# A two-layer graph kernel: another order for the last second-pass chunks, and one load for all constants

## The chip, the cores and the metric

The kernel runs on one core of one Trainium2 chip. The metric is the device time of one execution in microseconds (us); lower is better. All arithmetic is float32.

## What is computed

N = 8192 nodes, D = 64 features. `adj` is an 8192 x 8192 float32 matrix (256 MB), `x` is 8192 x 64. Cut to what matters:

```python
def layer0(x, adj, weight):
    return (adj @ x) @ weight

def layer1(x, adj, W):
    a = adj + jnp.eye(n)
    deg = a.sum(axis=1)
    dinv = jnp.where(deg > 0, deg ** (-0.5), 0.0)
    return ((dinv[:, None] * a * dinv[None, :]) @ x) @ W

x = layernorm(x + layer0(x, adj, L0_gnn_weight))
x = layernorm(x + layer1(x, adj, L1_gnn_W))
```

The second layer needs the first layer's rows for every node before it can use a column of `adj`, so part of `adj` has to be read a second time.

## The kernel before

**Tiling.** The rows of `adj` are cut into 8 blocks of 1024 rows, and its columns into 32 chunks of 256 columns. One chunk of one block is one load of 1 MB into one of 19 slots of on-chip memory (`slots`). "Chunk c of block b" is the unit of all that follows. A use of a chunk for one layer is four matmul calls (`add`, line 365): two column tiles by two halves of the block's rows, with `y` (layer 1) or `z` (layer 2) as the stationary operand. In the records each call is two instructions, so one chunk for one layer is 8 records of line 370.

**Stages.** First three small loads bring the weights, the constants and the 128 x 128 identity (lines 318 to 320), and four loads bring x transposed. TensorE folds the weights with the constants (lines 337 to 345) and multiplies x with the result (line 358). Then comes the long stream of chunk uses.

**Order of the stream.** `make_plan` writes it out by hand before the kernel is built, as a list of steps: "use" (a chunk), "end" (the sums of one block and layer are complete) and "turn" (TensorE's part of ending a block). A use has a kind: "one" is layer 1 alone, "both" is both layers on one load, "kept" is layer 2 on a chunk that is still in its slot, and "again" is layer 2 on a chunk that is loaded a second time. There are 400 uses (144 one, 112 both, 60 kept, 84 again) and 340 loads. `stream` adds one use, and before it runs any step whose count in `uses_left` has run out. `place_loads` gives each load the slot that is free earliest, and the number of uses after which SP's queue may issue it (`after`). SP issues the loads in the order of the plan, each behind a wait on `chunk_used`.

**Ending a block.** `end` first lets an open `turn` go, then books a new one two uses later (`TURN_LAG = 2`). In between ScalarE copies the sums out of PSUM (line 444) as soon as the block's last use is done. At the turn TensorE waits for that copy and transposes it (line 383 for layer 2, line 389 for layer 1). For a final end of layer 2 VectorE and ScalarE then work through the layer norm in turn (lines 555 to 579), and ScalarE issues the store of the block (line 464). ScalarE does all this in the order of the turns, so the copy of the next block can't start before it has issued the store of the one before, which waits for VectorE's line 579.

**Sums.** There are three pairs of PSUM banks (`PAIRS = 3`). `place_sums` gives a block a pair at its first use and frees it at its layer-2 end; the next owner waits for the copy that freed it.

**The last stretch.** When block 7's first layer has ended (use 348), what is left is layer 2 on the last chunks of blocks 0 to 5 ("again", 12, 8, 8, 4, 8 and 4 chunks), and the kept chunks 28 to 31 of blocks 7 and 6. Block 7's layer-2 end is booked by lines 111 and 112, four uses after its kept chunks were done. The plan from use 348 on, by use number:

```
uses 348-353   again, block 0          (turn of block 7, layer 1, before use 350)
uses 354-361   kept, blocks 7 and 6    -> end of block 6 (after use 361)
uses 362-366   again, block 0          turn 6 before 365; end of block 7 before 367
use  367       again, block 0          -> turn 7, then end of block 0 (both before 368)
uses 368-375   again, block 1          turn 0 before 370; end of block 1 before 376
uses 376-383   again, block 2          turn 1 before 378; end of block 2 before 384
uses 384-387   again, block 3          turn 2 before 386; end of block 3 before 388
uses 388-395   again, block 4          turn 3 before 390; end of block 4 before 396
uses 396-399   again, block 5          turn 4 before 398; end and turn of block 5 after 399
```

Of the kernel before, what the change touches and what calls it, by code (L numbers as in the profile page):

```python
# [40 lines left out]
ALU = mybir.AluOpType  # L41
# [3 lines left out]
P = 128  # L45
# [15 lines left out]
def again_in(b, blocks):  # L61


    mixed_in = {blocks - 3: (0,), blocks - 2: (1, 2), blocks - 1: (3,)}
    if b < blocks:
        return [(t, range(t + 2, b)) for t in mixed_in.get(b, ())]
    by_then = {t: first for first, ts in mixed_in.items() for t in ts}
    return [(t, range(by_then.get(t, t + 2), blocks)) for t in range(blocks - 2)]


def make_plan(blocks, per_block):

    steps, turning = [], []
    uses_left = {}

    def chunks(j):
        return range(j * per_block, (j + 1) * per_block)

    def turn():
        if turning:
            steps.append(("turn", *turning.pop()))

    def end(layer, b, final):
        turn()
# [12 lines left out]
    def kept_of(b):  # L102

        def kept():
            for c in chunks(b):
                steps.append(("use", "kept", b, c))
            if b:
                for c in chunks(b):
                    steps.append(("use", "kept", b - 1, c))
                end(2, b - 1, b == blocks - 1)  # L110
            if b == blocks - 1:
                uses_left[lambda: end(2, b, True)] = 2 * TURN_LAG
        return kept

    for b in range(blocks):

        order = [*range(b - 1), *range(b + 2, blocks), b - 1, b + 1, b]
        mine = [(j, c) for j in order if 0 <= j < blocks for c in chunks(j)]
        again = [(t, c, c == chunks(js[-1])[-1])
                 for t, js in again_in(b, blocks) for j in js for c in chunks(j)]  # L120
        spread = len(mine) - 1 - AGAIN_FROM
        done = 0
        for n, (j, c) in enumerate(mine):
            stream("both" if j < b else "one", b, c)
            due = min(len(again), max(0, n + 1 - AGAIN_FROM) * len(again) // spread)
            for t, c_again, last in again[done:due]:
                stream("again", t, c_again)
                if last:
                    end(2, t, False)
            done = due  # L130
        end(1, b, False)
        uses_left[kept_of(b)] = KEPT_LAG
    for t, js in again_in(blocks, blocks):
        for j in js:
            for c in chunks(j):
                stream("again", t, c)
        end(2, t, True)
    turn()
    return steps
# [61 lines left out]
    return parts, pairs  # L201


def two_layers(nc, adj_chunks, xT_halves, weights, consts, identity, out):
    n_chunks = adj_chunks.shape[0]
    D = weights.shape[1] // 2
    N = 2 * xT_halves.shape[1]
    BLOCKS = N // BLOCK
    TILES = N // P
# [13 lines left out]
    with ExitStack() as ctx:  # L223
# [10 lines left out]
        slots = sb("slots", [P, SLOTS, CHUNK_TILES, BLOCK])  # L234

        xT = slots[:, SLOTS - X_SLOTS:SLOTS].rearrange("p s k i -> p (s k i)")
        ident = sb("ident", [P, P])
        from_agg = sb("from_agg", [P, 2 * D])

        y = sb("y", [P, TILES, D])  # L240
# [2 lines left out]
        g = sb("g", [P, TILES, D])  # L243
        dinv = sb("dinv", [P, TILES])
        agg_sb = sb("agg_sb", [P, COLS])
        mixed = sb("mixed", [P, BT, D])
        squares = sb("squares", [P, BT, D])


        early = mixed[:].rearrange("p t d -> p (t d)")  # L250
        w_sb, from_x = early[:, 0:2 * D], early[:, 2 * D:8 * D]
        early_too = squares[:].rearrange("p t d -> p (t d)")
        c_sb, w1c = early_too[:, 0:3 * D], early_too[:, 3 * D:4 * D]
        sums = sb("sums", [P, BT])
        stat = sb("stat", [P, 2 * BT])
        root = sb("root", [P, 2 * BT])
# [58 lines left out]

        @block.sync
        def _(sp):
            sp.dma_start(w_sb, weights).then_inc(weights_loaded, 16)
            sp.dma_start(c_sb, consts).then_inc(weights_loaded, 16)
            sp.dma_start(ident[:], identity).then_inc(weights_loaded, 16)  # L320
            for i in range(X_LOADS):
                part = slice(i * N // 2 // X_LOADS, (i + 1) * N // 2 // X_LOADS)
                sp.dma_start(xT[:, part], xT_halves[:, part]).then_inc(x_loaded[i], 16)
            waited = 0
            for b, c, s, _, after in loads:
                if after > waited:
                    sp.wait_ge(chunk_used, after)
                    waited = after
                sp.dma_start(slots[:, s], adj_chunks[b * CHUNKS + c]).then_inc(slot_loaded[s], 16)

        @block.tensor
        def _(pe):

            pe.wait_ge(weights_loaded, 48)
            for a in range(2):
                lo, hi = D * a, D * a + D
                pe.matmul(fold_ps[lo:hi, 0:D], w0T[lo:hi], cent[lo:hi], start=True, stop=True)
# [38 lines left out]
            def turn(layer, n):  # L376

                pe.wait_ge(agg_copied, n + 1)
                if n:
                    pe.wait_ge(rows_read, n)  # L380
                if layer == 2:
                    for q in range(HT):
                        mm = pe.transpose(turn_ps[:, 0, q * P:(q + 1) * P],  # L383
                                          agg_sb[:, q * P:(q + 1) * P], ident[:])
                    mm.then_inc(halves_turned, 2)
                    return
                for a in range(2):
                    for q in range(HT):
                        mm = pe.matmul(tiles_ps[:, a * HT + q, :],  # L389
                                       agg_sb[half(a), q * P:(q + 1) * P], from_agg[half(a), :],  # L390
                                       start=True, stop=True)
                    mm.then_inc(halves_turned, 1)
# [23 lines left out]
        @block.scalar  # L416
        def _(act):

            act.wait_ge(weights_loaded, 48)
            act.wait_ge(from_x_zero, 1)  # L420
            for a in range(2):
                nc.scalar.copy(from_x[half(a), (3 * a + 1) * D:(3 * a + 2) * D],
# [17 lines left out]
            for n, (layer, b, final) in enumerate(turns):  # L440
                act.wait_ge(chunk_used, uses_by_end[n])
                if n:
                    act.wait_ge(halves_turned, 2 * n)
                nc.scalar.copy(agg_sb[:], banks_ps[:, 2 * pairs[n] + layer - 1, :]  # L444
                               ).then_inc(agg_copied, 1)
                if layer == 1:
                    n_one += 1
                    act.wait_ge(rows_mixed, n_one)
                    nc.scalar.activation(squares[:], g[:, b * BT:(b + 1) * BT, :], ACT.Square  # L449
                                         ).then_inc(squared, 1)  # L450
                    act.wait_ge(stat_ready, n_one)
                    nc.scalar.activation(root[:], stat[:], ACT.Sqrt).then_inc(rooted, 1)
                if final:
                    n_final += 1
                    for a in range(2):
                        tiles = slice(a * HT, (a + 1) * HT)
                        act.wait_ge(halves_mixed, 2 * (n_final - 1) + a + 1)
                        nc.scalar.activation(squares[:, tiles], mixed[:, tiles], ACT.Square  # L458
                                             ).then_inc(halves_squared, 1)
                    act.wait_ge(sums_ready, 2 * n_final)  # L460
                    nc.scalar.activation(root[:, 0:BT], sums[:], ACT.Sqrt, scale=1.0 / D,  # L461
                                         bias=eps[:, 0:1]).then_inc(rooted, 1)
                    act.wait_ge(out_ready, n_final)
                    act.dma_start(out[b], g[:, b * BT:(b + 1) * BT, :]).then_inc(out_stored, 16)  # L464
# [3 lines left out]
        def _(dve):  # L468
# [49 lines left out]
            for n, (layer, b, final) in enumerate(turns):  # L518
                gb, zb, db = (t[:, b * BT:(b + 1) * BT] for t in (g, z, dinv))
                if layer == 1:  # L520
# [12 lines left out]
                    link(v.reduce_sum(sums[:], zb[:, :, 0:D - 1], AX_X))  # L533
                    link(v.tensor_scalar(zb[:, :, D - 1], sums[:], -1.0, None, ALU.mult))
                    dve.wait_ge(squared, n_one)
                    link(v.reduce_sum(sums[:], squares[:], AX_X))
                    v.tensor_scalar(stat[:, 0:BT], sums[:], 1.0 / D, EPS, ALU.mult, ALU.add
                                    ).then_inc(stat_ready, 1)
                    dve.wait_ge(rooted, n_one + n_final)
# [5 lines left out]

                    link(v.tensor_tensor(gb, gb, over_features(rb[:, 0:BT]), ALU.mult))
                    dve.wait_ge(z_ready, n_one)
                    link(v.tensor_tensor(mixed[:], zb, over_features(db), ALU.mult))  # L548
                    link(v.tensor_tensor(gb, mixed[:], gb, ALU.add))  # L549
                    continue  # L550

                for a in range(2):
# [18 lines left out]
                for a in range(2):  # L571
# [4 lines left out]
                link(v.tensor_scalar(stat[:, 0:BT], sums[:], 1.0 / D, EPS, ALU.mult, ALU.add))  # L576
                dve.wait_ge(rooted, n_one + n_final)
                inverse_root(BT)
                v.tensor_tensor(gb, mixed[:], over_features(rb[:, 0:BT]), ALU.mult  # L579
                                ).then_inc(out_ready, 1)  # L580
                dve.wait_ge(out_ready, n_final)

# [36 lines left out]
```

## Time and profile before

| what | value |
|---|---|
| time, median of 3 runs | 970.3 us (968.96 to 970.56) |
| the profiled execution's own time | 971.25 us |
| its span (first to last instruction) | 969.5 us |
| mean granted TensorE clock | 0.996 |
| loads and stores | 361.58 MB |

The profile is one execution. Its times are microseconds from the start of the span, unless marked ns. PE is TensorE's matmuls, PEld its weight loads, DVE is VectorE, ACT is ScalarE, SP is the engine that issues the loads; a q behind a name is its instruction queue. L370 is line 370. The columns of each view are explained where its rows stand, below.

### The profile page before, as it was taken

The numbers are of one execution on the slowest core, as the hardware profiler recorded it, in microseconds if no ns is written. First come the engines' busy times: TensorE is split into PE (matmuls) and PEld (weight loads), VectorE is DVE, ScalarE is ACT, GpSimd is POOL, SyncE is SP. The second block draws the span as 40 slices with busy tenths as digits, with TensorE's granted clock in tenths as the row PEclk, the third lists the DMA queues.
The fourth block names the chain that finished last, engine by engine and source line by source line (L and its number), as shares of the span: only waits on it lengthen the run. The fifth ranks groups of instructions, "written<-read, shape, count | busy, mean of one in ns | idle before, by whom it ended". The sixth has DMA issues, their size and how long they took to land.

```text
span 969.5 us, 9697 instructions
## 1 busy us (share of the span) xinstructions
PE 939.2 (97%) x4376; PEld 326.2 (34%) x4376; DVE 116.4 (12%) x321; ACT 41.9 (4%) x97; POOL 0.2 (0%) x4
## 2 busy tenths in 40 slices
PE   7997989999999999999999999999999999999996
PEld 4442323333333333333333333333333333333332
DVE  2100200200020011000200002000002000031333
ACT  2100000000000000000000000000000000000111
POOL 0000000000000000000000000000000000000000
PEclk9999999999999999999999999999999999999998
DMA  9999999999989978995899988999997999989992
GB/s 353 422 421 422 422 421 420 421 421 421 422 338 424 421 286 347 409 404 218 321 422 354 422 315 300 423 386 409 412 321 255 419 363 350 361 322 422 422 421 89
DMA packets 51161, 361.58 MB, mean 373 GB/s; under 512 B 5680, under 2 KB 6064, under 8 KB 7600
## 3 DMA queue, kind: packets, MB, share of 16 engines
q1 hardware_dynamic: 49968, 358.86, 92.1%
q10 hardware_dynamic: 1152, 2.10, 0.6%
q8 instruction: 34, 0.56, 0.2%
q14 instruction: 7, 0.06, 0.0%
HBM read 358.84 MB, written 2.10 MB: 372 GB/s over the span
## 4 chain that ended last, share of the span: by engine, by line
PE 85%; DMA 12%; DVE 1%; ACT 0%; issue 0%; SPq 0%; ACTq 0%; DVEq 0%
PE banks_ps L370 80%; DMA slots<-adj_chunks 12%; PE banks_ps L358 3%; PE banks_ps L389 1%; PE banks_ps L383 1%; DMA slots<-xT_halves 1%; DVE mixed L563 0%; DVE mixed L555 0%; DVE g L579 0%; ACT agg_sb L444 0%; DVE sums L574 0%; ACT squares L458 0%; ACT root L461 0%; ACTq L464 0%; DVE rs L481 0%
## 5 line engine op out<-in xcount | busy, mean ns | idle before, releaser
L370 PE MATMUL banks_ps<-slots,y 128*64 128x512 f32 x2048 | 468.2, 594 | 12.4 <-DMA slots<-adj_chunks 11.2
L370 PE MATMUL banks_ps<-slots,z 128*64 128x512 f32 x2048 | 464.9, 594 | 0.0
L370 PEld LDWEIGHTS banks_ps<-slots,y 128*64 128x64 f32 x2048 | 146.1, 137 | 302.4 <-issue 268.9
L370 PEld LDWEIGHTS banks_ps<-slots,z 128*64 128x64 f32 x2048 | 146.6, 137 | 290.0 <-issue 289.9
L555 DVE TENSOR_TENSOR mixed<-banks_ps,dinv 128x256 f32<-128x256 f32 x36 | 15.2, 423 | 491.8 <-PE banks_ps L383 491.5
L444 ACT COPY agg_sb<-banks_ps 128x512 f32<-128x512 f32 x26 | 15.2, 585 | 784.7 <-PE banks_ps L370 771.0
L524 DVE TENSOR_TENSOR g<-banks_ps,g 128x512 f32<-128x512 f32 x8 | 5.5, 692 | 324.4 <-PE banks_ps L389 324.4
L358 PE MATMUL banks_ps<-mixed,slots 128*128 128x384 f32 x64 | 24.4, 541 | 1.4 <-DMA slots<-xT_halves 1.4
L358 PEld LDWEIGHTS banks_ps<-mixed,slots 128*128 128x128 f32 x64 | 12.7, 209 | 12.6 <-DVE z L512 3.5
L383 PE MATMUL banks_ps<-ident,agg_sb 128*128 128x128 f32 x72 | 11.9, 288 | 4.9 <-ACT agg_sb L444 4.9
L389 PEld LDWEIGHTS banks_ps<-from_agg,agg_sb 64*128 64x128 f32 x128 | 12.1, 187 | 6.5 <-issue 6.5
L383 PEld LDWEIGHTS banks_ps<-ident,agg_sb 128*128 128x128 f32 x72 | 7.6, 140 | 19.7 <-issue 12.2
L389 PE MATMUL banks_ps<-from_agg,agg_sb 64*128 64x128 f32 x128 | 13.7, 285 | 0.0
L566 DVE TENSOR_TENSOR g<-mixed,g 128x256 f32<-128x256 f32 x20 | 8.5, 425 | 0.7
L458 ACT ACTIVATE squares<-mixed 128x256 f32<-128x256 f32 x16 | 6.7, 417 | 30.6 <-DVE mixed L563 30.6
L449 ACT ACTIVATE squares<-g 128x512 f32<-128x512 f32 x8 | 5.0, 630 | 65.3 <-DVE g L524 65.3
L563 DVE TENSOR_TENSOR mixed<-mixed,g 128x256 f32<-128x256 f32 x16 | 6.8, 425 | 0.6
L574 DVE TENSOR_REDUCE sums<-squares 128x4 f32<-128x256 f32 x16 | 6.7, 416 | 1.2 <-ACT squares L458 1.2
L544 DVE TENSOR_TENSOR z<-z,gain 128x512 f32<-128x512 f32 x8 | 5.5, 692 | 0.3
L548 DVE TENSOR_TENSOR mixed<-z,dinv 128x512 f32<-128x512 f32 x8 | 5.5, 692 | 0.3
L549 DVE TENSOR_TENSOR g<-mixed,g 128x512 f32<-128x512 f32 x8 | 5.5, 692 | 0.3
L579 DVE TENSOR_TENSOR g<-mixed,rb 128x512 f32<-128x512 f32 x8 | 5.5, 692 | 0.3
(48 smaller groups left out, 76.7 us busy)
## 6 DMA issues: line engine op xcount, KB each, us to landing
slots<-adj_chunks SPq DMA_DIRECT2D x340, 1024.0 KB, 11.0
slots<-xT_halves SPq DMA_DIRECT2D x4, 512.0 KB, 6.2
out<-g ACTq DMA_DIRECT2D x8, 256.0 KB, 7.4
squares<-consts SPq DMA_DIRECT2D x1, 96.0 KB, 2.2
mixed<-weights SPq DMA_DIRECT2D x1, 64.0 KB, 1.8
ident<-identity SPq DMA_DIRECT2D x1, 64.0 KB, 2.0
```

What stands on the lines that cost most here:

```text
L358: mm = pe.matmul(banks_ps[:, 2 * PAIRS - 2 + q % 2 * GROUP + k, 0:6 * D], xT[:, col:col + P], from_x, start=True, stop=True)
L370: mm = pe.matmul(banks_ps[half(a), 2 * pair + layer - 1, :], stationary[:, c * CHUNK_TILES + k, :], slots[:, s, k, COLS * a:COLS * a + COL ...
L383: mm = pe.transpose(turn_ps[:, 0, q * P:(q + 1) * P], agg_sb[:, q * P:(q + 1) * P], ident[:])
L389: mm = pe.matmul(tiles_ps[:, a * HT + q, :], agg_sb[half(a), q * P:(q + 1) * P], from_agg[half(a), :], start=True, stop=True)
L444: nc.scalar.copy(agg_sb[:], banks_ps[:, 2 * pairs[n] + layer - 1, :]).then_inc(agg_copied, 1)
L458: nc.scalar.activation(squares[:, tiles], mixed[:, tiles], ACT.Square).then_inc(halves_squared, 1)
L524: v.tensor_tensor(gb, tiles_ps[:, :, 0:D], gb, ALU.add).then_inc(rows_mixed, 1)
L544: v.tensor_tensor(zb, zb, over_features(gain[:]), ALU.mult).then_inc(z_ready, 1)
L555: scaled = v.tensor_tensor(mixed[:, tiles], rows_ps[:, a], over_features(db[:, tiles]), ALU.mult)
L563: v.tensor_tensor(mixed[:, tiles], mixed[:, tiles], gb[:, tiles], ALU.add).then_inc(halves_mixed, 1)
L566: link(v.tensor_tensor(gb[:, tiles], mixed[:, tiles], gb[:, tiles], ALU.add))
L574: v.reduce_sum(sums[:, tiles], squares[:, tiles], AX_X).then_inc(sums_ready, 1)
```

## The change

Two things. First, in `make_plan`, block 7's second-layer end is no longer booked by a count, and the last "again" uses run in the order of blocks 0, 5, 3, 4, 1, 2 instead of 0 to 5, with block 7's end put between the two halves of block 4's eight chunks. The uses 0 to 367, the number of loads, their slots and their `after` values stay what they were; from load 308 on another chunk of `adj` is fetched into the slot. Second, weights, constants and identity are joined by the host into one array `params` of 128 x 448, loaded by one instruction, and `mixed`, `squares` and `ident` become parts of one allocation `work` so that it has one place to land in. The bytes are the same (224 KB).

The plan from use 362 on becomes:

```
uses 362-367   again, block 0     turn 6 before 365; end of block 0 before 368
uses 368-371   again, block 5     turn 0 before 370; end of block 5 before 372
uses 372-375   again, block 3     turn 5 before 374; end of block 3 before 376
uses 376-379   again, block 4     turn 3 before 378; end of block 7 before 380
uses 380-383   again, block 4     turn 7 before 382; end of block 4 before 384
uses 384-391   again, block 1     turn 4 before 386; end of block 1 before 392
uses 392-399   again, block 2     turn 1 before 394; end and turn of block 2 after 399
```

```diff
@@ make_plan
                 end(2, b - 1, b == blocks - 1)
-            if b == blocks - 1:
-                uses_left[lambda: end(2, b, True)] = 2 * TURN_LAG
         return kept
...
-    for t, js in again_in(blocks, blocks):
-        for j in js:
+    left = dict(again_in(blocks, blocks))
+
+    order = [0, 5, 3, 4, 1, 2]
+    assert sorted(order) == sorted(left) and left[4] == range(blocks - 2, blocks)
+    for t in order:
+        for j in left[t]:
             for c in chunks(j):
                 stream("again", t, c)
+            if t == 4 and j == blocks - 2:
+                end(2, blocks - 1, True)
         end(2, t, True)
@@ two_layers
-        ident = sb("ident", [P, P])
+        work = sb("work", [P, 2 * BT * D + P])
+        ident = work[:, 2 * BT * D:]
...
-        mixed = sb("mixed", [P, BT, D])
-        squares = sb("squares", [P, BT, D])
...
+        mixed = work[:, 0:BT * D].rearrange("p (t d) -> p t d", d=D)
+        squares = work[:, BT * D:2 * BT * D].rearrange("p (t d) -> p t d", d=D)
...
+        from_x, w1c = work[:, 0:6 * D], work[:, 6 * D:7 * D]
+        params_sb = work[:, 2 * BT * D - 5 * D:]
+        w_sb, c_sb = params_sb[:, 0:2 * D], params_sb[:, 2 * D:5 * D]
...
-            sp.dma_start(w_sb, weights).then_inc(weights_loaded, 16)
-            sp.dma_start(c_sb, consts).then_inc(weights_loaded, 16)
-            sp.dma_start(ident[:], identity).then_inc(weights_loaded, 16)
+            sp.dma_start(params_sb, params).then_inc(weights_loaded, 16)
...
-            pe.wait_ge(weights_loaded, 48)
+            pe.wait_ge(weights_loaded, 16)
...
-            act.wait_ge(weights_loaded, 48)
+            act.wait_ge(weights_loaded, 16)
```

## Rows read from the trace of the kernel before

**Rows 1.** The page: engine busy time, and the chain that ended last.
```profile
PE 939.2 (97%) x4376; PEld 326.2 (34%) x4376; DVE 116.4 (12%) x321; ACT 41.9 (4%) x97; POOL 0.2 (0%) x4
PE 85%; DMA 12%; DVE 1%; ACT 0%; issue 0%; SPq 0%; ACTq 0%; DVEq 0%
```

**Rows 2.** Windows: stretch, busy time (count) by engine, then granted clock, DMA share, GB/s.
```profile
41.00:174.00 133.00, 122.23 (x556) 40.03 (x552) 7.19 (x19) 2.80 (x5) 0.00 (x0) 1.00 1.01 421
174.00:266.00 92.00, 91.58 (x436) 31.55 (x436) 8.89 (x23) 2.52 (x5) 0.00 (x0) 1.00 1.01 421
266.00:860.00 594.00, 594.00 (x2816) 203.82 (x2814) 50.72 (x130) 12.42 (x24) 0.00 (x0) 1.00 0.92 361
860.00:949.10 89.10, 86.42 (x408) 29.94 (x406) 31.30 (x93) 11.17 (x26) 0.00 (x0) 0.98 0.99 408
```

**Rows 3.** Timeline of PE: start, duration, what, count, [idle before it <- releaser].
```profile
171.93 1.94 PE L370 MATMUL banks_ps<-slots,y 128*64 128x512 f32 x8 [0.56 <-DMA slots<-adj_chunks]
174.42 1.94 PE L370 MATMUL banks_ps<-slots,y 128*64 128x512 f32 x8 [0.55 <-DMA slots<-adj_chunks]
176.19 1.89 PE L370 MATMUL banks_ps<-slots,z 128*64 128x512 f32 x8
```

**Rows 4.** Timeline of the start: SP's queue, and two of TensorE's beginnings.
```profile
0.73 0.38 SPq L318 DMA_DIRECT2D mixed<-weights  x1
...
2.10 1.85 SPq L323 DMA_DIRECT2D slots<-xT_halves  x4
...
3.66 0.49 PE L337 MATMUL banks_ps<-squares,mixed 64*64 64x64 f32 x4 [3.66 <-DMA ident<-identity]
...
32.90 7.52 PE L370 MATMUL banks_ps<-slots,y 128*64 128x512 f32 x34 [1.22 <-issue]
```

**Rows 5.** The page, DMA issues: size of one in KB, median us from issue to landing.
```profile
squares<-consts SPq DMA_DIRECT2D x1, 96.0 KB, 2.2
mixed<-weights SPq DMA_DIRECT2D x1, 64.0 KB, 1.8
```

**Rows 6.** Windows (columns as in Rows 2) of the first microseconds.
```profile
4.00:5.00 1.00, 0.36 (x8) 0.17 (x4) 0.48 (x3) 0.57 (x3) 0.00 (x0) 1.00 0.80 188
10.00:20.00 10.00, 10.00 (x28) 5.33 (x27) 3.25 (x9) 3.42 (x12) 0.00 (x0) 1.00 1.01 426
```

**Rows 7.** Timeline of TensorE: the turns of blocks 6, 7 and 0.
```profile
889.74 0.66 PE L383 MATMUL banks_ps<-ident,agg_sb 128*128 128x128 f32 x4
...
896.19 0.66 PE L383 MATMUL banks_ps<-ident,agg_sb 128*128 128x128 f32 x4 [0.50 <-ACT agg_sb L444]
...
902.61 0.72 PE L383 MATMUL banks_ps<-ident,agg_sb 128*128 128x128 f32 x4 [2.18 <-ACT agg_sb L444]
```

**Rows 8.** Windows (columns as in Rows 2) after the turn of block 0.
```profile
903.30:906.60 3.30, 3.30 (x9) 0.96 (x10) 2.68 (x8) 1.14 (x3) 0.00 (x0) 0.52 1.01 420
906.60:908.00 1.40, 1.40 (x10) 0.52 (x8) 1.24 (x5) 0.00 (x0) 0.00 (x0) 1.00 1.04 432
```

**Rows 9.** Timeline of TensorE: the turns of blocks 1, 2, 3 and 4.
```profile
918.73 0.66 PE L383 MATMUL banks_ps<-ident,agg_sb 128*128 128x128 f32 x4
...
933.20 0.66 PE L383 MATMUL banks_ps<-ident,agg_sb 128*128 128x128 f32 x4
...
940.80 0.66 PE L383 MATMUL banks_ps<-ident,agg_sb 128*128 128x128 f32 x4
...
955.27 0.66 PE L383 MATMUL banks_ps<-ident,agg_sb 128*128 128x128 f32 x4
```

**Rows 10.** Timeline: ScalarE's copies for blocks 2 and 5, and TensorE's last uses.
```profile
929.88 0.58 ACT L444 COPY agg_sb<-banks_ps 128x512 f32<-128x512 f32 x1 [7.47 <-PE banks_ps L370]
...
955.86 3.65 PE L370 MATMUL banks_ps<-slots,z 128*64 128x512 f32 x16
...
961.05 0.58 ACT L444 COPY agg_sb<-banks_ps 128x512 f32<-128x512 f32 x1 [2.10 <-DVE g L579]
```

**Rows 11.** Windows (columns as in Rows 2) around the last landing of a chunk.
```profile
948.00:950.00 2.00, 2.00 (x12) 0.59 (x10) 0.00 (x0) 0.00 (x0) 0.00 (x0) 1.00 0.55 221
```

More of the change, by code:

```diff
@@ L201, in place_sums, with two_layers @@
     return parts, pairs
-def two_layers(nc, adj_chunks, xT_halves, weights, consts, identity, out):
+def two_layers(nc, adj_chunks, xT_halves, params, out):
     n_chunks = adj_chunks.shape[0]
-    D = weights.shape[1] // 2
+    D = out.shape[3]
     N = 2 * xT_halves.shape[1]
@@ L245, in two_layers @@
         agg_sb = sb("agg_sb", [P, COLS])
-        mixed = sb("mixed", [P, BT, D])
-        squares = sb("squares", [P, BT, D])
[L250 to L253, printed above, removed]
+        mixed = work[:, 0:BT * D].rearrange("p (t d) -> p t d", d=D)
[3 more added lines that the diff above has]
+        w_sb, c_sb = params_sb[:, 0:2 * D], params_sb[:, 2 * D:5 * D]
         sums = sb("sums", [P, BT])
@@ L383, in turn @@
                         mm = pe.transpose(turn_ps[:, 0, q * P:(q + 1) * P],
-                                          agg_sb[:, q * P:(q + 1) * P], ident[:])
+                                          agg_sb[:, q * P:(q + 1) * P], ident)
                     mm.then_inc(halves_turned, 2)
@@ L448, in _ @@
                     act.wait_ge(rows_mixed, n_one)
-                    nc.scalar.activation(squares[:], g[:, b * BT:(b + 1) * BT, :], ACT.Square
+                    nc.scalar.activation(squares, g[:, b * BT:(b + 1) * BT, :], ACT.Square
                                          ).then_inc(squared, 1)
@@ L535, in _ @@
                     dve.wait_ge(squared, n_one)
-                    link(v.reduce_sum(sums[:], squares[:], AX_X))
+                    link(v.reduce_sum(sums[:], squares, AX_X))
                     v.tensor_scalar(stat[:, 0:BT], sums[:], 1.0 / D, EPS, ALU.mult, ALU.add
@@ L547, in _ @@
                     dve.wait_ge(z_ready, n_one)
-                    link(v.tensor_tensor(mixed[:], zb, over_features(db), ALU.mult))
-                    link(v.tensor_tensor(gb, mixed[:], gb, ALU.add))
+                    link(v.tensor_tensor(mixed, zb, over_features(db), ALU.mult))
+                    link(v.tensor_tensor(gb, mixed, gb, ALU.add))
                     continue
@@ L578, in _ @@
                 inverse_root(BT)
-                v.tensor_tensor(gb, mixed[:], over_features(rb[:, 0:BT]), ALU.mult
+                v.tensor_tensor(gb, mixed, over_features(rb[:, 0:BT]), ALU.mult
                                 ).then_inc(out_ready, 1)
@@ L599 @@
     w0, w1 = np.asarray(L0_gnn_weight), np.asarray(L1_gnn_W)
-    weights = both_halves(np.concatenate([w0.T, w1.T], axis=1))
     expand = np.eye(D, dtype=np.float32)
@@ L606 @@
     cent = ident - np.float32(1.0 / D)
-    consts = both_halves(np.concatenate([cent, expand, expand.T], axis=1))
+    params = np.concatenate([
+        both_halves(np.concatenate([w0.T, w1.T, cent, expand, expand.T], axis=1)),
+        np.eye(P, dtype=np.float32)], axis=1)
     arrays = {"adj_chunks": adj_chunks, "xT_halves": np.ascontiguousarray(xT_halves),
-              "weights": weights, "consts": consts, "identity": np.eye(P, dtype=np.float32)}
+              "params": params}
     nc = bacc.Bacc("TRN2", target_bir_lowering=False, num_devices=1)
```

## The prediction

> **What bounds the kernel now.** I read the page first. TensorE is busy for 97% of the span, and the chain that ended last is PE 85% and DMA 12% [rows 1]. That says who, but not where, so the second view is the table of windows by stage [rows 2]. The reader is to see two kinds of stage in it. From 41 to 174 us the loads run at 421 GB/s with a DMA share of 1.01, and PE has gaps: 122.2 of 133 us busy. From 266 to 860 us PE is busy without a gap and the loads drop to 361 GB/s. So the loads set the pace first and TensorE sets it later. The timeline shows the handover [rows 3]: two chunks start 2.49 us apart (171.93, 174.42), each after a wait of 0.55 us for its load, and the next start, 176.19, has none. From 174 to 266 us PE lacks 92.00 - 91.58 = 0.42 us in all, from 266 to 860 nothing [rows 2]. The place of TensorE's whole later schedule is thus fixed by when the load stream began, and its length by the number of uses.
>
> The third view is the last stretch, from 860 us on: PE is busy for 86.4 of 89.1 us, at clock 0.98 instead of 1.00 [rows 2]. That is where the order is changed. The turns show what is missing [rows 7]: those of blocks 7 and 0 waited 0.50 and 2.18 us for ScalarE's copy, that of block 6 waited for nothing.
>
> **A ruler for the last stretch.** The turns of blocks 1, 2, 3 and 4 [rows 9] wait for nothing. Between 918.73 and 933.20, and again between 940.80 and 955.27, lie 8 uses and one turn: 14.47 us. Between 933.20 and 940.80 lie 4 uses and one turn: 7.60 us. So a use costs (14.47 - 7.60) / 4 = 1.7175 us and a turn 7.60 - 4 x 1.7175 = 0.73 us.
>
> **Part 1: ends further apart.** Before, the turns of blocks 6, 7 and 0 stand at uses 365, 368 and 370. From the first to the third (889.74 to 902.61, [rows 7]) took 12.87 us. Five uses and two turns are 5 x 1.7175 + 2 x 0.73 = 10.05 us. The stall is 2.82 us. It comes from ScalarE's order: the copy of the next block stands behind the store of the one before. The distance of two turns that this chain limits is 6.45 us and 6.42 us in the two cases. After the change the turns of blocks 0, 5, 3, 7 and 4 are 4 uses and a turn apart, 7.60 us. The chain needs 6.45 us, so it has 1.15 us of air each time, and its air doesn't shrink from one end to the next, because each chain starts at its turn and the turns are on time. The spacing of 4 uses is already in the trace: the turn at 940.80 came 7.60 us after the one before, without a wait [rows 9]. From turn 6 to turn 0 are 5 uses and one turn, 9.32 us, also over 6.45. Term: -2.82 us. From below it can't be more than the stall; from above, if one such distance missed by a little, it could be some tenths less.
>
> **Part 2: the clock behind the stall.** After that stall the granted clock was 0.52 from 903.3 to 906.6 us, that is mostly the lower of its two levels, 1.2 instead of 2.4 GHz, and 1.00 again right after [rows 8]. Before it fell, PE had stood still twice within 13 us. The price by the ruler: turn 0 to turn 1 took 918.73 - 902.61 = 16.12 us, where 8 uses and a turn take 14.47. That is 1.65 us. With no stall I take it as gone: -1.65 us. It could stay in whole (0) if something else lowered the clock. The runs shown scatter by 1.6 us (968.96 to 970.56), so it may be that not every execution pays it.
>
> **Part 3: the last end.** Before, block 5 has only 4 uses, so its sums are ready while ScalarE is still held by block 4. The copy started at 961.05, behind DVE's L579 [rows 10]. TensorE's last use was over at 955.27 + 0.73 + 2 x 1.7175 = 959.44 by the ruler (the records give 955.86 + 3.65 = 959.51). A copy that waits for nothing else starts 0.12 us after its block's last use: block 2's began at 929.88, and 933.20 - 2 x 1.7175 = 929.76. So it could have begun at 959.56, and 1.49 us was lost. After the change the last block has 8 uses; the turn ahead is 6 uses, 10.3 us, earlier, and its chain of some 6 us is long over. Term: -1.49 us. What follows the copy (8.45 us to the end of the span) is the same work for another block. Bounds: 0 to -1.6; the row is direct, so I take it whole.
>
> **Part 4: one load in place of three.** Today SP issues the first small load at 0.73 and the first quarter of x at 2.10 [rows 4], with the two other small loads between. The issues run ahead of the landings (64 KB took 1.8 us, 96 KB 2.2 us to land, [rows 5]), so the latencies overlap and only the issuing is on the way. One issue takes (2.10 - 0.73) / 3 = 0.46 us of the queue, so the x loads, and every chunk behind them in the same queue, are issued 2 x 0.46 = 0.91 us earlier. The joined 224 KB need 0.54 us at 421 GB/s, 0.08 us more than the gap to the next issue, which leaves 0.83 us. This carries to the end: the load stream has no hole until the handover at 174 us [rows 2, 3], and TensorE's schedule hangs on it. The bounds are wide, since the trace has no load of this size at the start. From 4 to 5 us the engines moved only 188 GB/s at a share of 0.80, against 426 later [rows 6]. If that slow beginning hangs on time and not on progress, 0.91 us more of it is worth 0.91 x 188 / 426 = 0.40 us. If it is due to the small pieces ahead and goes with them, up to two microseconds of it at 188 for 426 would be saved as well, 1.1 us, so 2.0 in all. I take -0.83, by the queue's rows. Below nothing (a loss) is not plausible: the bytes are equal and one queue carries them. The fold of the weights waits for the last small load until 3.66 us; one of 224 KB issued at 0.73 lands, by the 2.2 us of 96 KB plus 0.3 us for 128 KB more at 421 GB/s, near 3.2 us. Even a microsecond later would be hidden: TensorE starts on chunks at 32.90 with no wait for a load [rows 4], with several landed, and meets the load stream's pace only later.
>
> The Trainium skill, "DMA: Bandwidth & Descriptors", section "Anatomy of one DMA", gives each DMA a fixed cost of about 2.0 us, and its "Rules for kernel authors" say to coalesce small transfers. Read as a saving of two fixed costs this would be an estimated 4 us, and the time about 960 us. The same page's section "Issuing engines are not separate DMA queues" calls issue time usually small beside the DMA. The rows above show overlapped latencies, so this trace speaks for the issue time alone.
>
> **Added waits.** Block 7's pair of banks stays taken for some 13 uses longer, so blocks 5, 3 and 4 share the other two. Block 3's first use (372) waits for the copy of block 0 (ended before 368), block 4's (376) for that of block 5 (ended before 372). By the chain of 6.45 us each copy is done before its block's turn, two uses earlier than needed: 3.4 us of air. Behind such a wait all of TensorE's queue would stand, so it would show. SP's queue keeps its `after` values and is moved past nothing. ScalarE's queue has the same eight stores in another order.
>
> **What is late next.** The load stream. The last chunk lands at about 949.05 (221 GB/s in 948 to 950 is half a window at full rate, [rows 11]). After the change it lands at about 948.2, and its use would start at 959.44 - 0.83 - 4.47 - 1.72 = 952.4. 4.2 us of air remain.
>
> **The sum.** 0.83 + 2.82 + 1.65 + 1.49 = 6.79 us. The profiled execution took 971.25 us (span 969.5), so it would take 964.5, with a span of 962.7. It lies 0.95 us above the median of the runs; from the median, 970.3 - 6.8 = 963.5 us.
>
> **Rivals.**
> A. The clock still falls once in the last stretch. For: the fall came only after the second, longer wait, and what started it isn't shown. Against: in the 594 us without idle time it was 1.00 [rows 2]. Time: 963.5 + 1.65 = 965.2. Chance 7%.
> B. The start gives nothing: the first microseconds are bound by something that the order of issues doesn't move. For: 188 GB/s there. Against: queue order. Time: 964.3. Chance 6%.
> C. The last stretch becomes bound by loads. It decides only from a last landing 4.2 us later than reckoned; 10 us late, four loads, would give 963.5 + 5.8 = 969.3, no difference that can be told. Against: count and release points of the loads are unchanged. Chance 4%.
> D. Slower: the ends 4 uses apart don't fit. If the chain ran over 7.60 us, TensorE would stand at each of four turns (5, 3, 7, 4), and each standstill might cost the clock as the one in rows 8 did. With a wait of 0.6 us each: 4 x (0.6 + 1.65) = 9.0 us, 972.5. It decides from a chain of 8.1 us against the 6.45 measured. Chance 3%.
> E. The latencies of two small loads lie on the path, not their issues: 1.8 + 2.2 = 4.0 us [rows 5] in place of 0.83 gives 960.3 us. Against: x is issued at 2.10, before the first small load has landed (0.73 + 1.8 = 2.53). This is what the coalescing rule named above would do here. Chance 1%.
>
> **Numbers.** A measurement of this kernel can tell about 0.2% (1.9 us) from no change. My case has 79%, at 963.5 us. The range takes in the start's bounds (1.2 below, 0.4 above), rival A's 1.65 and a half microsecond of scatter: 961.8 to 966.0. Faster: 79 + 7 + 6 + 1 = 93%. Same: 4%. Slower: 3%.
>
> **What would show it.** Right: x issued near 1.2 us, the handover near 173.6, no wait of line 383 on line 444 before the last one, clock 1.00 from 860 us to the last use, the last copy starting 0.1 us after it, near 954.3. Wrong: a wait at use 372 or 376 for a copy, a wait for a load after 920 us, or a first x load that lands no earlier than before.

## The result

| | before | after |
|---|---|---|
| time, median | 970.04 us (4 runs, 968.96 to 970.56) | 964.68 us (4 runs, 963.84 to 964.89) |
| profiled execution | 971.25 us | 964.78 us |
| its span | 969.5 us | 963.0 us |

The ratio of after to before is 0.9942, with a 95% interval of 0.993 to 0.9955: the change makes the kernel 0.6% faster. The prediction was 963.5 us in a range of 961.8 to 966.0; the measured median lies in it, 1.2 us above the forecast. The span was forecast at 962.7 and is 963.0; part of that closeness is luck, since the start of the load stream, which both spans contain, scatters by 1 us from execution to execution (see the table of the experiments).

The page of after, first the busy time and the chain that ended last (they answer to [rows 1]), then the new load (it answers to [rows 5]):

```profile
PE 937.9 (97%) x4376; PEld 326.2 (34%) x4376; DVE 116.5 (12%) x321; ACT 42.0 (4%) x97; POOL 0.2 (0%) x4
PE 87%; DMA 12%; DVE 1%; issue 0%; ACT 0%; DVEq 0%
...
work<-params SPq DMA_DIRECT2D x1, 224.0 KB, 2.5
```

PE is busy for 1.3 us less than before with the same 4376 matmuls: a stretch at the lower clock is gone. The timeline of TensorE in after: the turns of blocks 6, 0, 5, 3, 7, 4 and 1, the last six uses, and the turn of block 2, the last ([rows 7], [rows 9] and [rows 10] of before):

```profile
889.23 0.66 PE L385 MATMUL banks_ps<-work,agg_sb 128*128 128x128 f32 x4
...
898.55 0.66 PE L385 MATMUL banks_ps<-work,agg_sb 128*128 128x128 f32 x4
...
906.15 0.66 PE L385 MATMUL banks_ps<-work,agg_sb 128*128 128x128 f32 x4
...
913.76 0.66 PE L385 MATMUL banks_ps<-work,agg_sb 128*128 128x128 f32 x4
...
921.36 0.66 PE L385 MATMUL banks_ps<-work,agg_sb 128*128 128x128 f32 x4
...
928.97 0.66 PE L385 MATMUL banks_ps<-work,agg_sb 128*128 128x128 f32 x4
...
943.44 0.66 PE L385 MATMUL banks_ps<-work,agg_sb 128*128 128x128 f32 x4
944.02 10.52 PE L372 MATMUL banks_ps<-slots,z 128*64 128x512 f32 x48
955.23 0.66 PE L385 MATMUL banks_ps<-work,agg_sb 128*128 128x128 f32 x4 [0.69 <-ACT agg_sb L446]
```

Only the last turn has a bracket: it waits 0.69 us for the copy of sums that TensorE has just finished. None of the turns before it waited. Their distances are 9.32 us (5 uses and a turn), four times 7.60 or 7.61, and 14.47. ScalarE's rows show how much air was left, and the last copy:

```profile
904.33 0.59 ACT L446 COPY agg_sb<-banks_ps 128x512 f32<-128x512 f32 x1 [2.10 <-DVE g L581]
...
954.59 0.59 ACT L446 COPY agg_sb<-banks_ps 128x512 f32<-128x512 f32 x1 [7.47 <-PE banks_ps L372]
```

The first copy still waits for line 581 of the block before, yet is over at 904.92, 1.23 us before the turn at 906.15. The last one waits for TensorE and for nothing else, where block 5's waited for DVE [rows 10]. The window of after (columns as in [rows 2]) over the last stretch, which takes in the place where the stall was:

```profile
860.00:948.00 88.00, 88.00 (x426) 30.82 (x424) 34.07 (x103) 12.92 (x30) 0.00 (x0) 1.00 1.00 410
```

PE has no idle time in 88 us, at clock 1.00. At the start, the issue of x came earlier, but the handover from loads to TensorE ([rows 3], [rows 4]) by less:

```profile
0.73 0.38 SPq L322 DMA_DIRECT2D work<-params  x1
...
1.17 1.84 SPq L325 DMA_DIRECT2D slots<-xT_halves  x4
...
3.30 0.49 PE L339 MATMUL banks_ps<-work 64*64 64x64 f32 x4 [3.30 <-DMA work<-params]
...
173.91 1.94 PE L372 MATMUL banks_ps<-slots,y 128*64 128x512 f32 x8 [0.54 <-DMA slots<-adj_chunks]
175.68 1.89 PE L372 MATMUL banks_ps<-slots,z 128*64 128x512 f32 x8
```

x is issued 0.93 us earlier (2.10 to 1.17), and the last wait for a load ends 0.51 us earlier (174.42 to 173.91). But in the first 10 us the DMA engines of after moved no more than those of before. The windows (columns as in [rows 2]), before and after:

```profile
0.00:10.00 10.00, 4.08 (x20) 2.53 (x21) 1.82 (x9) 2.20 (x6) 0.20 (x4) 1.00 0.74 250
```

```profile
0.00:10.00 10.00, 5.01 (x22) 3.12 (x23) 1.83 (x9) 2.84 (x9) 0.20 (x4) 1.00 0.78 241
```

### The profile page after: what moved, and what is told of

The parts are those of the page before. It is cut to its first block, busy times and chain, and to the rows that moved or that the text cites. A ratio compares the mean times of both kernels' runs of the same rounds, so it can differ in the third digit from the quotient of the medians.

```text
span 963.0 us, 9695 instructions
## 1 busy us (share of the span) xinstructions
PE 937.9 (97%) x4376; PEld 326.2 (34%) x4376; DVE 116.5 (12%) x321; ACT 42.0 (4%) x97; POOL 0.2 (0%) x4
## 4 chain that ended last, share of the span: by engine, by line
PE 87%; DMA 12%; DVE 1%; issue 0%; ACT 0%; DVEq 0%
PE banks_ps L372 82%; DMA slots<-adj_chunks 11%; PE banks_ps L360 3%; PE banks_ps L391 1%; PE banks_ps L385 1%; DMA work<-params 0%; DVE work L565 0%; DVE work L557 0%; DVE g L581 0%; ACT agg_sb L446 0%; PE banks_ps L339 0%; PE banks_ps L345 0%; DVE work L504 0%; DVE work L500 0%; DVE sums L576 0%
## 5 line engine op out<-in xcount | busy, mean ns | idle before, releaser
L557 DVE TENSOR_TENSOR work<-banks_ps,dinv 128x256 f32<-128x256 f32 x36 | 15.2, 423 | 485.8 <-PE banks_ps L385 485.5
L360 PE MATMUL banks_ps<-work,slots 128*128 128x384 f32 x64 | 24.9, 552 | 0.8 <-DVE from_agg L506 0.8
L360 PEld LDWEIGHTS banks_ps<-work,slots 128*128 128x128 f32 x64 | 13.0, 213 | 12.3 <-issue 3.6
L385 PEld LDWEIGHTS banks_ps<-work,agg_sb 128*128 128x128 f32 x72 | 7.5, 140 | 15.4 <-issue 13.8
L385 PE MATMUL banks_ps<-work,agg_sb 128*128 128x128 f32 x72 | 11.8, 287 | 0.7 <-ACT agg_sb L446 0.7
L568 DVE TENSOR_TENSOR g<-work,g 128x256 f32<-128x256 f32 x20 | 8.5, 425 | 0.7
L460 ACT ACTIVATE work<-work 128x256 f32<-128x256 f32 x16 | 6.7, 418 | 31.4 <-DVE work L565 31.4
L565 DVE TENSOR_TENSOR work<-work,g 128x256 f32<-128x256 f32 x16 | 6.8, 425 | 0.6
L576 DVE TENSOR_REDUCE sums<-work 128x4 f32<-128x256 f32 x16 | 6.7, 416 | 1.2 <-ACT work L460 1.2
L551 DVE TENSOR_TENSOR g<-work,g 128x512 f32<-128x512 f32 x8 | 5.5, 692 | 0.3
```

The source lines that it names most:

```text
L360: mm = pe.matmul(banks_ps[:, 2 * PAIRS - 2 + q % 2 * GROUP + k, 0:6 * D], xT[:, col:col + P], from_x, start=True, stop=True)
L385: mm = pe.transpose(turn_ps[:, 0, q * P:(q + 1) * P], agg_sb[:, q * P:(q + 1) * P], ident)
L557: scaled = v.tensor_tensor(mixed[:, tiles], rows_ps[:, a], over_features(db[:, tiles]), ALU.mult)
L565: v.tensor_tensor(mixed[:, tiles], mixed[:, tiles], gb[:, tiles], ALU.add).then_inc(halves_mixed, 1)
L568: link(v.tensor_tensor(gb[:, tiles], mixed[:, tiles], gb[:, tiles], ALU.add))
L576: v.reduce_sum(sums[:, tiles], squares[:, tiles], AX_X).then_inc(sums_ready, 1)
```

## The experiments

Two numbers are read from each profile: the handover, that is the start of the last row of PE that waits for a load, and the span less the handover. The first tells of the start of the kernel, the second of the order of its end, with the scatter of the start taken out. Both, and the rate of the DMA engines in the first 10 us, are those of the one profiled execution. The times are medians of all executions of a kernel; e1 to e4 were measured together, so were e5, e6, e7 and e9, and so were e8, e10, e11 and e12.

| kernel | handover | span | span less handover | GB/s, 0 to 10 us | median time (runs) |
|---|---|---|---|---|---|
| before | 174.42 | 969.5 | 795.1 | 250 | 970.04 (4) |
| e2: one load, old order | 173.62 | 968.7 | 795.1 | 261 | 970.57 (10) |
| e3: e2, 8 uses last | 174.10 | 967.7 | 793.6 | 257 | 967.89 (10) |
| e4: after, blocks in the order 0 to 5 | 174.32 | 964.9 | 790.6 | 250 | 966.27 (4) |
| after | 173.91 | 963.0 | 789.1 | 241 | 964.68 (4) |
| e1: three loads, new order | 173.77 | 962.9 | 789.1 | 243 | 964.61 (4) |
| e5: after, one gap of 2 uses | 173.33 | 964.7 | 791.4 | 271 | 967.80 (10) |
| e6: after, one gap of 3 uses | 173.74 | 963.4 | 789.7 | 273 | 965.08 (4) |
| e9: after, seven small loads | 175.69 | 964.8 | 789.1 | 171 | 966.41 (6) |
| e7, e10: after, two chunks before x | 172.51, 173.55 | 961.6, 962.6 | 789.1, 789.1 | 291, 281 | 963.39 (1), 963.29 (4) |
| e12: after, one chunk before x | 172.95 | 962.0 | 789.1 | 282 | 963.38 (4) |
| e8: after, x contiguous | 172.00 | 961.1 | 789.1 | 301 | 963.40 (4) |
| e11: e10 and e8 | 171.89 | 961.0 | 789.1 | 311 | 962.64 (4) |

**e1, the order alone.** `make_plan` of after in the kernel before.

> The kernel before with the new order alone; the three small loads stay. My theory: the stall (2.82 us), the lower clock behind it (1.65) and the late last copy (1.49) are the order's, so the profiled span falls by 5.96 us from 969.5 to 963.5, while the handover from the load stream to TensorE stays at 174.4 us. Rival (the gain of the change is partly from the joined load, or the start differs from execution to execution by as much as the 0.51 us seen): the handover is near 173.9 although three loads are there.

The end is after's to 0.1 us, and the time (964.58 to 964.69) is after's. The rival has a point too. This kernel has three loads, and its x is issued late, but its handover stands where those with one load do:

```profile
2.11 1.85 SPq L327 DMA_DIRECT2D slots<-xT_halves  x4
...
173.77 1.94 PE L374 MATMUL banks_ps<-slots,y 128*64 128x512 f32 x8 [0.54 <-DMA slots<-adj_chunks]
```

So the 0.51 us between the profiles of before and after are no measure of the joined load: six executions with one load and x first (after, e2 to e6) have their handover between 173.33 and 174.32, 173.84 on average; the two with three loads stand at 174.42 and 173.77, 174.10 on average. The difference, 0.26 us, is smaller than the scatter. The rates of the first 10 us say the same: 259 GB/s on average in the six, 246.5 in the two, which at 421 GB/s makes some 0.3 us.

**e2, the load alone.** `make_plan` of before in the kernel after.

> The kernel after with the order of before; one joined load stays. My theory: only the start moves, the handover stands at 173.9 us and the span at 969.0, with the stall of 2.8 us and a low clock behind the turn of block 0. Rival (what lowered the clock is a matter of the execution and not of the stall): no low clock here, and a span of 967.3.

Ratio to before 1.0003 (0.9993 to 1.0014): no difference that can be told. (The median of e2, 970.57, lies higher than its ratio because of the two groups below.) Its turns of blocks 7 and 0, and the windows behind them (columns as in [rows 2]), show stall and low clock as in [rows 7] and [rows 8]:

```profile
895.38 0.66 PE L381 MATMUL banks_ps<-work,agg_sb 128*128 128x128 f32 x4 [0.50 <-ACT agg_sb L442]
...
901.80 0.66 PE L381 MATMUL banks_ps<-work,agg_sb 128*128 128x128 f32 x4 [2.17 <-ACT agg_sb L442]
```

```profile
902.00:906.00 4.00, 4.00 (x14) 1.40 (x14) 2.89 (x9) 1.13 (x3) 0.00 (x0) 0.58 1.01 418
906.00:910.00 4.00, 4.00 (x20) 1.29 (x18) 1.03 (x3) 0.00 (x0) 0.00 (x0) 0.99 1.02 421
```

The profiled span of 968.7 speaks for my theory, but only for this execution. Ten runs make two groups: four from 968.05 to 969.28 us at a mean clock of 0.997, six from 970.48 to 971.27, five of them at 0.994. The kernel before scatters over the same range: of 41 executions in the three later comparisons the lower 25 took 969.0 us on average and the upper 16 took 970.7, though the line between them isn't sharp (cut at the widest gap, the upper group has 13). The 1.7 us between the groups fit the 1.65 us of [rows 8], together with the scatter of the start. My reading is that the clock falls behind the stall in some executions and not in others. The profiles of before, e2 and e3 each show one fall; no profile of an execution of the lower group was kept for a kernel with this stall, and none at a mean clock of 0.994, so for them it is inferred from the times. Against it being a matter of the execution alone: the 31 executions of after, e1 and e7 to e12, which have no stall, all have a mean clock of 0.997 or more, and no kernel among them spreads by more than 1.4 us.

**e3, a block of 8 uses last.**

```diff
-    for t, js in again_in(blocks, blocks):
-        for j in js:
+    left = dict(again_in(blocks, blocks))
+    for t in [0, 1, 2, 3, 5, 4]:
+        for j in left[t]:
```

> The kernel after, but block 7's end booked as before and the last blocks in the order 0, 1, 2, 3, 5, 4, so that a block with 8 uses comes last. My theory: the last copy of ScalarE starts 0.1 us after TensorE's last use and 1.49 us are saved against the one joined load alone: span 967.5; the stall of 2.8 us and the clock loss stay. Rival (the end is bound by something other than ScalarE's order): the copy is as late as before, span 969.0.

Span less handover fell by 1.5 us against e2, as forecast (1.49). The low clock stayed, as the window shows (columns as in [rows 2]), and ScalarE's last copy waits for TensorE alone:

```profile
903.00:906.00 3.00, 3.00 (x8) 0.80 (x10) 2.52 (x7) 1.13 (x3) 0.00 (x0) 0.51 0.98 409
...
959.29 0.58 ACT L443 COPY agg_sb<-banks_ps 128x512 f32<-128x512 f32 x1 [7.48 <-PE banks_ps L369]
```

**e4, block 7's end moved, the rest in the old order.**

```diff
-    order = [0, 5, 3, 4, 1, 2]
+    order = [0, 1, 2, 3, 4, 5]
```

> The kernel after, but with the blocks in the order 0, 1, 2, 3, 4, 5 and block 7's end between the halves of block 4. My theory: the stall between the turns of blocks 6 and 0 and the low clock behind it are gone (4.47 us), the late last copy (1.49 us) stays: span 964.5. Rival (the low clock isn't the stall's): one stretch of low clock stays somewhere from 890 us on, span 966.1.

Span less handover is 4.5 us under e2's, as forecast (4.47). PE has no idle time from 180 us to the last turn, at clock 1.00 (columns as in [rows 2]), and the only waiting turn is the last:

```profile
180.00:954.90 774.90, 774.90 (x3676) 266.41 (x3672) 93.75 (x254) 27.33 (x58) 0.00 (x0) 1.00 0.93 370
...
957.12 0.66 PE L385 MATMUL banks_ps<-work,agg_sb 128*128 128x128 f32 x4 [2.17 <-ACT agg_sb L446]
```

That turn waits 2.17 us where the last turn of after waits 0.69: the 1.5 us of the last copy. The two parts add up: 1.5 + 4.5 = 6.0 us, which is what after has less than before (795.1 to 789.1).

**e5 and e6, ends closer again.** Block 7's end is put after the second (e5) or third (e6) chunk of block 4's first four.

```diff
                 stream("again", t, c)
-            if t == 4 and j == blocks - 2:
-                end(2, blocks - 1, True)
+                if t == 4 and c == chunks(blocks - 2)[1]:
+                    end(2, blocks - 1, True)
```

> The kernel after with block 7's end two uses earlier, so its turn comes 2 uses and one turn (4.17 us) after block 3's. My theory: TensorE's turns can't be closer than the 6.45 us of ScalarE's and VectorE's chain, so the turn of block 7 waits 2.28 us and the span is 965.3; in those executions in which the clock then falls, 1.65 us more (966.9). If the fall needs the stall and hangs on chance, the times split in two groups, about 967.0 and 968.6. Rival (the chain is pipelined and 6.45 us is no limit of its own): span 963.0.

> The kernel after with block 7's end one use earlier: its turn comes 3 uses and one turn (5.88 us) after block 3's. My theory: a wait of 0.57 us, span 963.6, and no fall of the clock, as it fell only behind the 2.2 us wait. Rival D of the prediction (each short standstill costs the clock too): span 965.2 and one stretch of low clock.

Span less handover rose by 2.3 us in e5 and by 0.6 in e6, to the tenth what a least distance of 6.45 us gives. The turns of blocks 3, 7 and 4 in e5, and that of block 7 in e6:

```profile
913.17 0.66 PE L385 MATMUL banks_ps<-work,agg_sb 128*128 128x128 f32 x4
...
919.58 0.66 PE L385 MATMUL banks_ps<-work,agg_sb 128*128 128x128 f32 x4 [2.17 <-ACT agg_sb L446]
...
930.62 0.66 PE L385 MATMUL banks_ps<-work,agg_sb 128*128 128x128 f32 x4
```

```profile
920.00 0.66 PE L385 MATMUL banks_ps<-work,agg_sb 128*128 128x128 f32 x4 [0.47 <-ACT agg_sb L446]
```

913.17 to 919.58 is 6.41 us. From 919.58 to 930.62 are 11.04 us, which is 6 uses and a turn at full clock: in this execution the clock did not fall behind a wait of 2.17 us. The ten runs of e5 are again two groups, five from 966.44 to 967.38 us (clock 0.997 to 0.998) and five from 968.22 to 969.13 (0.995 to 0.996). So the fall of the clock in e5 is inferred from its times: the averages of the groups are 1.8 us apart, and no profile of the upper one was kept. e3 splits the same way, six from 966.33 to 968.03 us and four from 969.07 to 969.48, and there the profile shows the fall (969.48). e6 has one group, 964.26 to 965.23. Rival D's premise, that a short wait also costs the clock, did not show in four runs. Nor does it in the load-bound stretch of before: from 41 us to the handover TensorE waits 21 times for a load, up to 0.6 us each, at a granted clock of 1.00 ([rows 2], [rows 3]).

**e9, the constants in seven loads.**

```diff
-            sp.dma_start(params_sb, params).then_inc(weights_loaded, 16)
+            for i in range(7):
+                part = slice(i * D, i * D + D)
+                sp.dma_start(params_sb[:, part], params[:, part]).then_inc(weights_loaded, 16)
```

> The kernel after with its constants in seven loads of 32 KB in place of one, the same bytes; x is then issued at about 3.95 us in place of 1.17. My theory of the prediction (the issue of x sets the start of the load stream): the handover moves from about 174.0 to 176.8 us and the time rises by 2.7 us. Rival (something else limits the loads' rate in the first 8 us, so earlier or later issues of x hardly matter): under 1 us.

Neither: x was issued 2.83 us later, the time rose by 1.7 us and the handover, against the mean of the six, by 1.85. One small load more costs 0.3 us, about two thirds of its issue (2.83 / 6 = 0.47 us). Two fewer would by that be worth 0.6 us; the handovers show 0.26, and the times of e1 and e2 nothing that can be told.

**e7 and e10, chunks before x.** Where does the start lose its time, if not in the queue? The windows of the first microseconds (columns as in [rows 2]), first in after, then in e7, which issues two chunk loads ahead of the four x loads:

```profile
3.00:4.00 1.00, 0.70 (x8) 0.51 (x8) 0.00 (x0) 0.70 (x5) 0.00 (x0) 1.00 0.99 262
4.00:5.00 1.00, 0.12 (x3) 0.12 (x4) 0.67 (x3) 0.22 (x1) 0.00 (x0) 1.00 0.63 143
5.00:6.00 1.00, 0.58 (x8) 0.39 (x8) 0.35 (x2) 0.00 (x0) 0.00 (x0) 1.00 0.90 262
```

```profile
4.00:5.00 1.00, 0.13 (x4) 0.00 (x0) 0.67 (x3) 0.34 (x3) 0.00 (x0) 1.00 1.11 467
5.00:6.00 1.00, 0.70 (x8) 0.51 (x8) 0.22 (x2) 0.00 (x0) 0.00 (x0) 1.00 1.00 410
...
8.00:10.00 2.00, 0.00 (x0) 0.00 (x0) 0.00 (x0) 0.00 (x0) 0.00 (x0) 1.00 0.93 266
```

```diff
+            for b, c, s, _, _ in loads[:2]:
+                sp.dma_start(slots[:, s], adj_chunks[b * CHUNKS + c]).then_inc(slot_loaded[s], 16)
             for i in range(X_LOADS):
...
-            for b, c, s, _, after in loads:
+            for b, c, s, _, after in loads[2:]:
```

> The kernel after with the first two chunk loads issued ahead of the x loads. If the slow rate of the first 8 us (140 to 350 GB/s) belongs to the x loads and their rows of 4 KB, the chunk loads with rows of 8 KB that now stand there run near 421 GB/s, and the low rates move to where x comes, some 5 us later. If it belongs to the first microseconds whatever is loaded, the rates by microsecond stay as they are and from 8 us on are full. The handover stays at 174.0 in both, within 0.4.

The low rate moved with x: from 4 to 6 us, where chunks now are, the rate is 467 and 410 GB/s, and the dip (266) stands at 8 to 10 us, where x now is. e10, the same kernel again, has the same 266 there, and e12, with one chunk ahead, has its 266 from 6 to 7 us. So this dip belongs to the x loads. That the handover would stay was wrong: it came at 172.51. The same kernel again:

> The same kernel as e7_chunks_first, now timed. If its earlier handover (172.5 against 173.3 to 174.3 in six executions with x first) is real, the handover is under 173 again and the time is 963.4, 1.3 us under the kernel after. If it was scatter, 964.6.

Its profiled execution has the handover at 173.55, so the forecast of "under 173" failed there; the other three took 963.2 to 963.3 us. The gain over the kernel after is about a microsecond.

**e8, x contiguous.** The host lays x out as four arrays of 128 x 1024, so that a load's rows of 4 KB follow each other.

```diff
-                sp.dma_start(xT[:, part], xT_halves[:, part]).then_inc(x_loaded[i], 16)
+                sp.dma_start(xT[:, part], xT_halves[i]).then_inc(x_loaded[i], 16)
```

> The kernel after with x laid out by the host so that each of its four loads reads one contiguous 512 KB (rows of 4 KB back to back, where they stood 16 KB apart). If the spacing of the rows makes the x loads slow, the rates of 3 to 8 us rise from 140-350 to near 421 GB/s, some 2.5 MB by 10 us become 2.9, and handover and time fall by 1 us. If it is the first microseconds or the short rows themselves, nothing moves: handover 173.3 to 174.3 us, time 964.6.

Its windows and its handover:

```profile
3.00:4.00 1.00, 0.68 (x8) 0.51 (x8) 0.00 (x0) 0.67 (x5) 0.00 (x0) 1.00 1.00 401
4.00:5.00 1.00, 0.12 (x4) 0.09 (x4) 0.67 (x3) 0.24 (x1) 0.00 (x0) 1.00 0.85 324
5.00:6.00 1.00, 0.61 (x8) 0.42 (x8) 0.32 (x2) 0.00 (x0) 0.00 (x0) 1.00 1.01 279
```

```profile
172.00 1.94 PE L372 MATMUL banks_ps<-slots,y 128*64 128x512 f32 x8 [0.56 <-DMA slots<-adj_chunks]
```

The rates rise, though not to 421 throughout (from 3 to 8 us 356 GB/s on average, where the five other kernels with one load and x first have 292 to 320 and after has 258), and the handover at 172.00 lies 1.3 us before the earliest of the six. That execution is the fastest of its four, though (962.91 us, the others 963.17 to 964.30), and the four overlap after's. By the averages of all executions spaced rows cost 1.0 us: 964.5 us in after, 963.5 in e8.

**e11 and e12.** Both edits together, and one chunk ahead of x in place of two.

> Two chunk loads first and x contiguous. If the x loads' spacing matters, x after the chunks no longer shows the dip of 266 GB/s at 8 to 10 us, and the time falls by a few tenths more, to 963.0. If not, as e10, 963.4.

> One chunk load first in place of two. If what matters is that the engines have long rows to move while the first microseconds pass, one chunk (1 MB, 2.5 us of full rate) covers only the part up to some 5 us: handover between e10 and after, near 173.2, time 964.0.

e11 is the fastest kernel of this study: 962.53 to 962.80 us in four runs, all under the lowest of e8, e10 and e12, which were measured with it, and under after's lowest, and a ratio to before of 0.9928 (0.9914 to 0.9943; after had 0.993 to 0.9955). The dip is gone (columns as in [rows 2]):

```profile
8.00:10.00 2.00, 0.00 (x0) 0.00 (x0) 0.00 (x0) 0.00 (x0) 0.00 (x0) 1.00 1.00 410
```

e12 came at 963.38 us, no different from e10, where 964.0 was forecast: one chunk ahead gave as much as two. Averaged over their executions, x contiguous (e8) and chunks ahead of x (e10, e12) are worth 1.0 to 1.1 us each against after, and both together (e11) 1.9. So neither edit is the larger part. What the chunks ahead win is not told by the dip, which they only move; why they help was not tried.

## Why the prediction was right, point by point

- **What bounds the kernel: right.** In all of the profiles made with the new order and its gaps of 4 uses, the span less the handover is 789.1 us, whatever was done to the start, from 171.89 to 175.69 us of handover. A delay of the load stream goes to the end one for one.
- **The stall of 2.82 us and the least distance of 6.45 us: right.** e4 removes it by block 7's end alone; e5 and e6 bring back 2.3 and 0.6 us where 2.28 and 0.57 were forecast. The air at the new turns was put at 1.15 us and is 1.2. Rival D, ends 4 uses apart that don't fit, is excluded by this.
- **The clock, 1.65 us: right in size for the profiled execution, wrong as a constant.** It was written down as possible that not every execution pays it, and that is so: some 13 to 16 of 41 executions of the kernel before are in the upper group around 970.7 us, and the profiled one (971.25) was of that kind. The median of the 41 is in the lower group. The prediction subtracted a full 1.65 us from a median of three runs of which two were high; 970.3 lies 0.4 us under the upper group, to which the 1.65 belong. Against the lower group of before (969.0) the order is worth 2.82 + 1.49 = 4.3 us, and 969.0 less after's 964.7 is 4.3. Rival A, one fall of the clock left in the last stretch, did not come: after has 1.00 from 860 to 948 us.
- **The last copy, 1.49 us: right.** e3 shows it by itself.
- **One load in place of three, 0.83 us: the mis-sized term, and in effect rival B (6%).** The step that failed is that all loads behind in the queue shift with their issue. x was issued 0.93 us earlier; the handovers differ by 0.26 us on average, and the times of after and e1 not at all (964.68, 964.61). Rival B had said so: the start gives nothing, 964.3 us. The lower bound of 0.40 us, from the slow first microseconds, was the nearer end. The low rates of the start were seen [rows 6], but taken for a matter of starting up; e7, e8, e10 and e11 show that a good part is the x loads. The rate of the first 10 us did not rise with the earlier issue (250 and 243 GB/s with three loads, 241 to 273 with one); what holds it down there besides the spacing of x's rows stays open. What is missing of the 0.83 us, 0.6 to 0.8, is the larger part of the 1.2 us by which the forecast was low; the 0.4 us of the clock's term is the rest. That the time still lay in the range is owed to the width given to the start and to rival A, not to this term.
- **Rival E, two latencies of some 2 us each: excluded.** Six more small loads cost 1.7 us in all in e9, so latencies of some 2 us each lie beside one another and can't be added up. The Trainium skill, "DMA: Bandwidth & Descriptors", section "Anatomy of one DMA — SWDGE (gpsimd) path", gives about 2.0 us plus the bytes by 436 GB/s for one DMA issued from GpSimd, by which an estimate for 224 KB is 2.5 us. The loads here are issued by SP; the profile of after has 2.5 us from issue to landing, so this trace agrees on the size of the latency.
- **What is late next, and rival C:** nothing was. In after no use behind 174 us waited for a load, and block 3's and block 4's banks were free in time.

## What to carry to other kernels

Where a list of ends shares one serial chain on other engines, measure the least distance of two ends (here 6.45 us) and give every pair of them, the last ahead of all, more matmul time than that. Here the rest of the order was free: e4, with the blocks in another order, lost only the 1.5 us of its last end. Read the point at which the bound changes hands in each profile and compare what lies before and behind it separately: here that took the scatter of the start out and left differences that add up to 0.1 us. And before shortening a queue of issues, look whether the transfers behind it run at full rate; if they don't, their layout can be worth more than their start, as it was here (1.0 us against 0.3 at most).

## What the runs showed of the hardware

- In a dense stretch, behind a wait of 2.2 us of TensorE, the granted clock fell to its lower level (granted clock 0.50 to 0.54 in whole microseconds) in the profiles of before, e2 and e3, where a wait of 0.5 us had come 6.4 us earlier, and cost 1.65 us by the ruler in before. It did not fall in the profile of e5, which has the one wait of 2.2 us alone. By the times it fell in some of the executions: 6 of 10 in e2, 4 of 10 in e3, 5 of 10 in e5, 13 to 16 of 41 in before. Behind a wait of 0.5 us alone it fell in none of four by the times (e6). What decides in a single execution was not tried.
- While four loads of 512 KB with rows of 4 KB that stood 16 KB apart were under way, the DMA engines moved 258 to 320 GB/s from 3 to 8 us (six profiles), and with the rows back to back 356 (e8, one profile). The Trainium skill, "DMA: Bandwidth & Descriptors", section "Latency and other measured facts", tells of slow copies between HBM tensors for row spacings from 512 KiB up; here a spacing of 16 KB already showed, at the start of a kernel. Why it costs was not settled.
- The handover of one and the same start scattered by 1 us between executions (173.33 to 174.32), more than the joined load was worth. In the same six the rate of the first 10 us lay between 241 and 273 GB/s, which at 421 GB/s is 0.8 us.
